# A graph network kernel: node tables as one stage with a fixed order of PSUM banks, and both ends of the counting stage reworked

**Profile.** How to read it: one execution, slowest core, us unless ns; L and a number is a source line. 1 busy time by engine, 2 the same in 40 slices (tenths; PEclk the granted TensorE clock), 3 DMA queues, 4 the chain that set the end, 5 groups by cost and what they waited for, 6 DMA issues and landing times. The chain is left out here.

```text
span 4024.5 us, 62394 instructions
## 1 busy us (share of the span) xinstructions
PE 3474.9 (86%) x17780; PEld 2367.3 (59%) x17781; DVE 2592.9 (64%) x4166; ACT 2043.8 (51%) x3817; POOL 1764.5 (44%) x1877
## 2 busy tenths in 40 slices
PE   4998559999448999979999999939799998899984
PEld 3776324445226777757777777734446775457752
DVE  7998447777635999969989888743313443224445
ACT  4887335555213666656666666511116771047731
POOL 4777755454204766579888888500000000000001
PEclk9999779999767999989999999969899999999997
DMA  6333121112114776665555555332001000000000
GB/s 157 70 61 56 28 76 41 44 47 76 72 34 151 216 209 207 177 184 159 157 161 156 160 159 155 104 130 80 0 0 58 27 14 0 21 27 21 20 1 26
DMA packets 363157, 356.54 MB, mean 89 GB/s; under 512 B 189989, under 2 KB 305057, under 8 KB 362762
## 3 DMA queue, kind: packets, MB, share of 16 engines
q1 hardware_dynamic: 276390, 170.23, 15.2%
q0 software_dynamic: 58048, 159.12, 14.4%
q10 hardware_dynamic: 28580, 25.38, 1.9%
HBM read 299.04 MB, written 55.21 MB: 88 GB/s over the span
## 5 line engine op out<-in xcount | busy, mean ns | idle before, releaser
L1668 PEld LDWEIGHTS psum<-message,scaled 128*128 128x128 f32 x1992 | 379.2, 190 | 194.2 <-issue 159.6
L1668 PE MATMUL psum<-message,scaled 128*128 128x256 f32 x1992 | 485.3, 380 | 0.0
L282 POOL DMA_INDIRECT records<-stage,index x320 | 379.9, 1187 | 137.8 <-issue 136.6
L305 PE MATMUL psum<-other_hot,attr_parts 125*96 125x512 f32 (+1 forms) x1920 | 390.0, 364 | 44.0 <-DVE other_hot L403 43.4
L1700 ACT ACTIVATE scaled<-mhot,rec_m 128x128 f32<-128x128 bf16 x1328 | 420.0, 390 | 2.2 <-POOL mhot L1630 2.2
L1630 POOL TENSOR_SCALAR mhot<-lane,rec_m 128x128 bf16<-128x128 f16 x332 | 408.1, 1230 | 11.3
L1620 POOL DMA_INDIRECT xsrc<-xs_d,rec_m x332 | 354.3, 1067 | 120.9 <-issue 53.2
L305 PEld LDWEIGHTS psum<-other_hot,attr_parts 125*96 125x96 f32 x1920 | 288.2, 165 | 145.6 <-issue 39.4
L1329 POOL DMA_INDIRECT source<-p_d,rec_h x332 | 315.5, 950 | 130.8 <-issue 100.1
L1689 ACT ACTIVATE left<-psum 128x512 f32<-128x512 f32 x332 | 198.2, 597 | 306.9 <-PE psum L1652 306.9
L2149 DVE CUSTOM_DVE_ANT_0 s<-psum,near_by 128x1280 f32<-128x1280 f32 x160 | 232.2, 1488 | 187.6 <-PE psum L2053 177.8
(11 more groups left out here) (289 smaller groups left out, 6795.1 us busy)
## 6 DMA issues: line engine op xcount, KB each, us to landing
stack<-stack_d SPq DMA_DIRECT2D x332, 128.0 KB, 3.7
stack_d<-parts SPq DMA_DIRECT2D x166, 128.0 KB
features<-in_edge_attr SPq DMA_DIRECT2D x20, 750.0 KB
near_by<-by_target_d SPq DMA_DIRECT2D x20, 640.0 KB, 4.0
w<-in_L_gnn_W SPq DMA_DIRECT2D x24, 512.0 KB, 4.1
records<-blank ACTq DMA_DIRECT2D x1, 6640.0 KB, 39.6
record<-records SPq DMA_DIRECT2D x83, 80.0 KB
rec_h<-records SPq DMA_DIRECT2D x83, 80.0 KB
```

Source lines behind the costliest of these rows:

```text
L282: nc.gpsimd.indirect_dma_start(k.records[:, :], bass.IndirectOffsetOnAxis(ap=index[b][:, f:f + 1], axis=0), stage[b][:, f, :], None).then_ ...
L305: mm = nc.tensor.matmul(ps_sums[:, c0:c0 + cw], parts[n.two][:, j, f], hot[f % HOTS][:, c0:c0 + cw], start=n.fixed and n.g == 0 and f == 0 ...
L1668: last = nc.tensor.matmul(by_kind[:, 0:2 + m:1 + m], scaled[t][:, 1 + m], message[t][:, 4 + m:8:3 - m], start=False, stop=t % 2 == 1 and m ...
```

**Old kernel.**

| what | us |
|---|---|
| median of 3 runs | 4025.94 (4019.62 to 4037.75) |
| the profiled execution | 4026.54, span 4024.5 |
| last scatter of the sort issued / memset of counts starts | 521.7 / 526.05 |
| the counting loop's last store is issued | 1049.30 |
| second norm's last part starts / first load of the node tables issued | 1106.98 / 1111.23 |
| store of xs issued / landed | 1234.1 / 8.1 later |
| busy over the span: PE, DVE, ACT, POOL | 3474.9, 2592.9, 2043.8, 1764.5 |

**Computes.**

```python
def L0(node_feat, edge_feat, dst):
    agg = segment_sum(edge_feat, dst)
    h = relu(concatenate([node_feat, agg], -1) @ W1 + b1)      # 608 -> 1024
    h = relu(h @ W2 + b2)                                      # 1024 -> 1024
    y = h @ W3 + b3                                            # 1024 -> 512
    return layernorm(y) * gamma + beta
x = layernorm(x + L0(x, ...))

# L1, the part by nodes; x0 is 128 wide, x1 is 128 x 3
p0, p1 = x0 @ W_pre0 + b_pre0, einsum('nuc,uv->nvc', x1, W_pre1)
n1 = sqrt(sum(x1 * x1, axis=-1) / 3.0)
g = silu(concatenate([x0, n1], -1) @ W_g1 + b_g1) @ W_g2 + b_g2
xg = merge(g[:, :128], x1 * g[:, 128:, None])
xs = merge(xg0 @ W_nd0 + b_nd0, einsum('nuc,uv->nvc', xg1, W_nd1))
# then by edges: p0[dst], p1[dst], p1[src], xs[src], and a segment sum
...
```

**Patch.** In `count_and_mlp`: the first 8 pieces of the MLP (four flips, and two blocks of the first layer in two halves each) run before the first group; w3, b2 and b3 are loaded after the first two groups' records, and gamma and beta with them; GpSimd and VectorE each clear half of the counts; GpSimd adds beta to x tile by tile during the last groups, and VectorE measures the MLP's rows there too. In `tensor_nodes`: all blocks become one; 45 uses of a PSUM bank have a fixed order, even ones emptied by ScalarE and odd ones by VectorE; sums of squares, roots, sigmoids, products and the gating go by chunks of columns, two of the three squares on ScalarE; the loads are issued by SyncE; xs is stored in three parts.

```diff
...
+def shared_out(pieces, lead, groups):
+    first, rest = pieces[:lead], pieces[lead:]
+    whole, done, share = sum(p[0] for p in rest), 0, [[] for _ in range(groups)]
+    for piece in rest:
         share[min(groups - 1, done * groups // whole)].append(piece)
         done += piece[0]
-    return share
+    return first, share
...
+        g_row, be = keep("g0", [P, D]), keep("be0", [P, D])
+        stats = keep("mlp_stats", [P, TILES, 1, 6])
+        affine_in, shifted, lead_loaded = k.sem("mlp_affine_in"), k.sem("x_shifted0"), k.sem("lead_loaded")
...
+            lead, share = shared_out(mlp_pieces(), CHUNKS[0][1] // P + 4, GROUPS)
+            pieces = lead + [p for group in share for p in group]
+            last_bank = {(p[1], p[3]): p[2] for p in pieces}
+            bank_of = {(p[1], p[3] * blocks + p[4]): p[2] for p in pieces if p[1] in ("first", "second")}
+            rows_bank = {p[4]: p[2] for p in pieces if p[1] == "rows"}
+            whole = GROUPS // SLOTS * SLOTS - SLOTS
...
-                    for out, in_ in ((w1e[:], a["L0_gnn_W1"][D:D + EA96, :]), (b1[:], columns(a["L0_gnn_b1"])),
-                                     (b2[:], columns(a["L0_gnn_b2"])), (w3[:], weight(a["L0_gnn_W3"])),
-                                     (b3[:], row_of(a["L0_gnn_b3"]))):
-                        sp.dma_start(out, in_).then_inc(mlp_loaded, 16)
+                    for out, in_ in ((w1e[:], a["L0_gnn_W1"][D:D + EA96, :]), (b1[:], columns(a["L0_gnn_b1"]))):
+                        sp.dma_start(out, in_).then_inc(lead_loaded, 16)
...
                     for g in range(-2, GROUPS):
                         n = turn(g + 2)
+                        if g == 0:
+                            for out, in_ in ((b2[:], columns(a["L0_gnn_b2"])), (w3[:], weight(a["L0_gnn_W3"])),
+                                             (b3[:], row_of(a["L0_gnn_b3"]))):
+                                sp.dma_start(out, in_).then_inc(mlp_loaded, 16)
+                            for out, in_ in ((be[:], spread(a["L0_gnn_beta"])), (g_row[:], spread(a["L0_gnn_gamma"]))):
+                                sp.dma_start(out, in_).then_inc(affine_in, 16)
...
-                    nc.gpsimd.memset(counts[:], 0.0).then_inc(cleared, 1)
+                    nc.gpsimd.memset(counts[:, 0:TILES * COLS // 2], 0.0).then_inc(cleared, 1)
+                    def shift_x(t):
+                        nc.gpsimd.tensor_tensor(k.x[:, t], k.x[:, t], be[:], ALU.add).then_inc(shifted, 1)
                     def key_hots(near):
                         n = near(1)
+                        if n.fixed and n.g == whole + 1:
+                            pool.wait_ge(affine_in, 32)
+                            pool.wait_ge(mlp_filled, last_bank["flip", len(CHUNKS) - 1] + 1)
+                        if n.fixed and whole < n.g < whole + TILES:
+                            shift_x(n.g - whole - 1)
...
+                    for t in range(GROUPS - whole, TILES):
+                        shift_x(t)
+                    pool.wait_ge(shifted, TILES)
...
+                    act.wait_ge(lead_loaded, 16 * 2)
+                    for _, kind, bank, c, at, half in lead:
+                        if half == 1:
+                            drain(kind, bank, c, at)
                     other(turn(0))
-                    act.wait_ge(mlp_loaded, 16 * 5)
+                    act.wait_ge(mlp_loaded, 16 * 3)
...
-                    pe.wait_ge(mlp_loaded, 16 * 5)
+                    for _, kind, bank, c, at, half in lead:
+                        if kind == "first" and half == 0:
+                            pe.wait_ge(lead_loaded, 16 * 2)
+                        piece(kind, bank, c, at, half)
                     for g in range(GROUPS):
                         count(turn(g))
+                        if g == 0:
+                            pe.wait_ge(mlp_loaded, 16 * 3)
...
-                    dve.wait_ge(cleared, 1)
+                    v.memset(counts[:, TILES * COLS // 2:], 0.0).then_inc(cleared, 1)
+                    dve.wait_ge(cleared, 2)
+                    def measure(t):
+                        dve.wait_ge(mlp_drained, rows_bank[t] + 1)
+                        v.bn_stats(stats[:, t, 0], y[:, t]).then_inc(k.norm, 1)
...
+                        if n.fixed and whole <= n.g < whole + CHUNKS[-1][0] // P:
+                            measure(n.g - whole)
                     over_groups(dve, step, 0, 1)
...
-            with nc.Block() as block:
-                @block.scalar
-                def _(act):
-                    act.dma_start(be[:], spread(a["L0_gnn_beta"])).then_inc(affine_in, 16)
-                    act.dma_start(g[:], spread(a["L0_gnn_gamma"])).then_inc(affine_in, 16)
-                @block.gpsimd
-                def _(pool):
-                    pool.wait_ge(affine_in, 32)
-                    nc.gpsimd.tensor_tensor(k.x[:], k.x[:], be[:][:, None, :].broadcast_to([P, TILES, D]), ALU.add
-                                            ).then_inc(shifted, 1)
-                    pool.wait_ge(shifted, 1)
-                @block.vector
-                def _(dve):
-                    for t in range(TILES):
-                        nc.vector.bn_stats(stats[:, t, 0], y[:, t]).then_inc(k.norm, 1)
...
+                    for t in range(min(GROUPS + 1 - whole, CHUNKS[-1][0] // P), TILES):
+                        measure(t)
+        k.norm_n += TILES
+        apply_norm(k, y, stats, D)
+        add_scaled(k, y, g_row)
...
+        rest_loads = 4 + 3 + 9
...
+        banks = [("flip", t) for t in range(TILES)] + [("p0", c) for c in range(len(CHUNKS))] + [("p1", t) for t in range(TILES)]
+        banks += [(kind, c, j) for kind in ("g1", "g2") for c in range(len(CHUNKS)) for j in range(2)]
+        banks += [("xs", t) for t in range(TILES)]
+        number = {bank: n for n, bank in enumerate(banks)}
+        def out_of(n):
+            return (by_dve, d0 + n // 2 + 1) if n % 2 else (by_act, a0 + n // 2 + 1)
+        def both_out(engine, *bank):
+            engine.wait_ge(*out_of(number[bank]))
+            engine.wait_ge(*out_of(number[bank] - 1))
...
+            @block.sync
+            def _(sp):
+                for out, in_ in ((wp0[:], a["L1_gnn_W_pre0"]), (bp0[:], columns(a["L1_gnn_b_pre0"])),
+                                 (wp1[:], a["L1_gnn_W_pre1"]), (ws1[:], weight(a["L1_gnn_W_s1"]))):
+                    sp.dma_start(out, in_).then_inc(first_in, 16)
...
+                both_out(sp, "p1", TILES - 1)
+                sp.dma_start(k.p1_d.rearrange("(t p) c -> p t c", p=P), p1[:, :, 0:384]).then_inc(k.tables, 16)
+                for t0, t1 in ((0, 4), (4, 8), (8, TILES)):
+                    both_out(sp, "xs", t1 - 1)
+                    sp.dma_start(k.xs_d.rearrange("(t p) c -> p t c", p=P)[:, t0:t1], xs[:, t0:t1]).then_inc(k.tables, 16)
+                sp.wait_ge(rest_in, 16 * rest_loads)
+                sp.wait_ge(k.tables, 64)
...
+            @block.tensor
+            def _(pe):
+                def product(n, terms, at):
+                    for i, (w, x) in enumerate(terms):
+                        last = nc.tensor.matmul(k.psum[:, n % 8, at], w, x, start=i == 0, stop=i == len(terms) - 1)
+                    return last
+                for n, (kind, at, *rest) in enumerate(banks):
+                    if n >= 8:
+                        pe.wait_ge(*out_of(n - 8))
+                    if kind == "flip":
+                        for j in range(4):
+                            last = nc.tensor.transpose(k.psum[:, n % 8, j * P:(j + 1) * P], planar(at, j), k.ident[:])
+                    elif kind == "p0":
+                        if at == 0:
+                            pe.wait_ge(first_in, 16 * 4)
+                        both_out(pe, "flip", last_tile(at))
+                        last = product(n, [(wp0[:], xp[:, 0, span(at)])], slice(0, CHUNKS[at][1]))
+                    elif kind == "p1":
+                        if at == 0:
+                            pe.wait_ge(steps, 1)
+                        pe.wait_ge(*out_of(number["p0", at * P // BANK]))
+                        tile = slice(at * P, at * P + P)
+                        for m in range(3):
+                            product(n, [(xp[:, 1 + m, tile], wp1[:])], slice(m * P, m * P + P))
+                        last = product(n, [(p0[:, tile], wsum[:])], slice(384, 384 + HID))
+                    elif kind == "g1":
+                        pe.wait_ge(rest_in, 16 * rest_loads)
+                        pe.wait_ge(act_steps, roots(at))
+                        column = slice(rest[0] * P, rest[0] * P + P)
+                        last = product(n, [(wg1[:, 0, column], xp[:, 0, span(at)]), (wg1[:, 1, column], n1[:, span(at)])],
+                                       slice(0, CHUNKS[at][1]))
+                    elif kind == "g2":
+                        pe.wait_ge(dve_steps, swishes(at))
+                        column = slice(rest[0] * P, rest[0] * P + P)
```

(178 more changed lines are left out.)

100 lines of the change are left out of this document (35 added, 65 removed).

**Outcome.** New time over old: 0.9723, so faster.

The kernel takes 3913.44 us (median of four runs, 3909.4 to 3915.64) against 4024.58 us before (four runs): ratio 0.9723, 95% interval 0.9708 to 0.9738, so 111 us less. The profiled execution took 3915.64 us, span 3913.9.

The account below looks back on a forecast made before the run. Stages in series, with TensorE the limit in the counting loop from 560 and VectorE pacing the node tables up to the gating. Savings 12 + 28 + 64 = 104 us take 4026 to 3922 us, range 3902 to 3943.

Parts of the forecast that it names:

- the loop's start: Counting loop's head: records near 534, first count some 4 us earlier, then the loop only shrinks; about 12 us saved.
- the node tables: Node-table stage, 132 us before: ends after 58 to 71 us, taken as 68, so 64 us saved.
- Behind the loop: Between loop and norm: gamma and beta loads and GpSimd's shift move into the loop; norm near 1051.5, 28 us saved.
- The start of the node tables: Node tables' first flip, at 1129.7 behind 20 loads and the memsets: these 18 us vanish.
- VectorE's work sets the pace of the node tables: Node tables: VectorE's 31 us of work up to the gating sets the pace; gating done near 43, xs from 39.
- xs at half clock, "since the gap ahead stays": End of node tables: gap ahead of xs stays; ten tiles take 27 us at clock 0.50, about 14 at full.
- its forecast of 68: Node-table stage's length in us, taken from a range of 58 to 71 because the gap ahead of xs stays.
- The way to slower that the prediction named: Counting loop: clock 0.50 for a quarter of its 504 us adds about 125 us, near 4047; slower's chance 0.01.

**Why the prediction was right, and where its terms were off.**

The prediction was 3922 us (3902 to 3943); measured were 3913.4. The direction and the range held. That the sum came as near as this is partly luck, since two terms missed in opposite directions: the loop's start was put 5.5 us too high, the node tables 11.4 too low.

The main cause of the outcome: TensorE's pauses in the node tables were closed, and with them the stretches at half clock that they led to. The stage of the node tables went from 131.4 to 56.0 us, 75.4 of the 111. Of these, 18.5 are the loads and memsets ahead of the first flip (a transpose of x on TensorE), 20 the pause ahead of the first gate products, 12 the two shorter pauses (ahead of the second gate products and of xs, the last products), 17 the clock (first gate products 2.9, second 1.9, xs 12.5), 5.7 the last store, and 1.8 the flips and the products behind them. With only the ends of the counting stage changed the kernel took 3990.5 us, so the node tables account for 77 of the measured time too, and the two ends for 34.

**The loop's start, forecast 12 us, measured 6.5: mis-sized.** Eight pieces of the MLP (flips and first-layer blocks) were to run before the counting loop, in time that was idle anyway, and to end near 540; the first count was to come 4 us earlier than before. The pieces ended at 547.9, and the first count came 3.4 us later than before: ScalarE waited for the bias b1 before it emptied the first bank, though a flip needs no bias, which cost TensorE 4.9 us; and TensorE was at clock 0.50 until 542. With the eight pieces back in the loop the first count came at 538 and the loop ended only 1.6 to 3.1 us later. About 5 us come from the records landing ahead of w3 and from the memset in halves, the rest from the pieces.

**Behind the loop, forecast 28 us, measured 28.0.** The load of gamma, GpSimd's shift of x and the statistics went under the loop, where TensorE was the limit; the norm starts 2.1 us behind the store of the counts instead of 30.1. With only the ends changed this stretch gave the same 28.0.

**The start of the node tables, forecast 18 us, measured 18.5.** Flips need neither the loads nor the memsets; they now start with the stage.

**VectorE's work sets the pace of the node tables, gating done near 43 us and xs from 39: the times near, the pace wrong.** Gating was done at 39.2 us and xs began at 37.0. But VectorE was busy 37.1 of the 56.0 us, and TensorE 50.6, in the 52.1 us up to the end of xs. TensorE set the pace, and stood still for 0.8 us at the longest. The order of VectorE's work is what made that possible: with the splits put back ahead of the sums of squares, in the merged stage, a pause of TensorE of 12.7 us came back and the kernel took 3927.7 us, 14 more. What the merging into one block gives without that order is not shown, as no run keeps separate blocks with it.

**xs at half clock, "since the gap ahead stays": wrong, and the 12 us by which the stage beat its forecast of 68.** That a pause ahead of xs means half clock in xs was right; that the pause stays was not. xs began at 37.0, followed the second gate products without any pause, stayed at 1.00 and took 15.8 us instead of 28.3. The prediction had both prices (27 and 14) and picked the wrong one. It overlooked that the first chunk is gated while TensorE still works on the second gate products of the last chunk: it was ready 1.6 us before they ended. With the gating as one product a pause of 4.9 us came back and the kernel took 3930.0 us, 17 more. With chunks kept but TensorE waiting for the last one at every step, pauses of 2.9 and 2.2 us, by themselves 5.1, made the stage 18.5 us longer and the kernel took 3929.9; 10.6 of them are xs at half clock.

**Why that clock was so dear.** In the kernel before, the first gate products also started at 0.50 after a pause and were back at 1.00 after 5.7 us, the second after 3.5. xs was not after 28. Each of its ten tiles has a bias added by a product of ones times the bias, one row deep. With the gating as one product and this bias product left out (so that the scalar part of xs lacks its bias), the clock returned 5.7 us into xs, TensorE was through xs in 12 us, and the kernel took 3917.1 us in one run instead of 3930.0. Of what xs lost, about 10 us are the bias products' own time at half clock (a tile takes 2.73 us with and 1.70 without) and 5 to 6 the clock's return. So the pause sets the clock low, and by this one trace the bias products keep it there. The Trainium skill, page "TensorE: Matmul & The Clock Gate", section "HAM oscillation — how this bites in real kernels", describes a kernel in which TensorE waits for a DMA between groups of products and starts each group at half clock again. The trace agrees, here with waits for VectorE: 0.50 after the pause of 5.3 us.

The way to slower that the prediction named, half clock in the counting loop, did not come: the loop ran at 1.00 once past 542.

**What to carry to other kernels.**

When a chain of small blocks is merged, look first at what TensorE's pauses hold: work that nobody on the chain waits for (splits, memsets, later weights) goes behind what the next product needs, and a step is cut into chunks where that lets the next product start before the last one ends. Price a pause with the clock that follows it, and above all with what runs after it: here 5 us of pause cost 17. Look also at small bias products inside a stream: here one took 0.6 us of the 1.5 us of each tile even at full clock. Moving it into the step that empties the bank is worth a try; no run here did that. And before loading work into an idle start, check what each engine waits for there, down to a bias that the first step does not use.

**What the runs showed of the hardware.**

- With a product one row deep in each tile of xs (ones 1 x 128 by bias 1 x 128, one product in five) the granted clock stayed at 0.50 for 28 us with TensorE busy 27.6 of them; without it, in one trace, the clock rose 5.7 us in. That the single row is the reason is not shown. At 1.00 these products did not bring the clock down within the 15 us of xs; after a pause of 2.2 us the clock fell once xs had begun.
- The wait for the clock differs without them too: in the stage behind the node tables, with none of them up to then, TensorE was busy without a break for 9 us (1143.6 to 1152.8) before the clock rose.
- The one-row product is not cheap: it lengthened a tile of xs from 0.90 to 1.50 us at 1.00, and from 1.70 to 2.73 at 0.50, as a fifth product beside four that are 128 rows deep.
- A pause of 2.9 us was enough for the clock to fall, 1.4 to 2.8 us after its start; in the pause of 5.3 us of the kernel before it was still 1.00 at 2.8 us and lower after that. So the clock does not fall equally soon in every pause, and short ones are not safe.
- Flips lift the clock: between 1080 and 1082 it went from 0.50 to 1.00 while TensorE did nothing but transposes against the identity (f32, issued with `nc.tensor.transpose`). The Trainium skill, "TensorE: Matmul & The Clock Gate", Part 4 ("PE-mode transpose"), says the full clock does not engage for them. The trace of this kernel shows that it does, as these flips are issued, and the measurement decides.
